# Encoder jobs of a 4-layer transformer kernel: feed-forward layers and value products placed together, residual biases added by TensorE

## The edit

In the encoder jobs, the value products of quad 1, the third and fourth quarter of the first layer and the whole second layer stand after the passes of position 29; ScalarE's column copy (`ffn_x`) moves from 25 to 24, the max transposes, their copy and their load from 34, 34, 35 to 31, 31, 32, and the second residual addition from 39 to 30. VectorE no longer adds the two biases; TensorE adds them in PSUM with one 96-row bf16 product each over the bank, from three bf16 parts that VectorE makes once per layer. A value product waits for the last of four GpSimd clears only at its last key tiles.

```diff
+                def bias_product(k):
+                    mm4(bankR[:], ones_b[0:96, :], bias_parts[0:96, k, :].unsqueeze(1).broadcast_to([96, TT, D]), stop=False)
@@ pv
-                            pe.wait_ge(future_cleared, 4 * (QUADS * (b + j) + g + 1))
+                            pe.wait_ge(future_cleared, 4 * (QUADS * (b + j) + g) + 3)
...
+                    if tiles_of_keys[-1] == TT - 1 and b + j < CLEARED:
+                        pe.wait_ge(future_cleared, 4 * (QUADS * (b + j) + g + 1))
@@ out_project
+                        if j % JOBS == 0:
+                            pe.wait_ge(bias_ready, (b + j) // JOBS + 1)
+                        bias_product(1)
@@ ffn_down
+                    if t == 0:
+                        bias_product(0)
...
-                                   start=(ft == 0), stop=(ft == FT - 1))
+                                   start=False, stop=(t == TT - 1 and ft == FT - 1))
@@ places on TensorE
-                    extras += [(lambda b, j, ft=ft: ffn_up(b, j, ft), -1, ((26, 1), (27, 1), (30, 0), (30, 0))[ft])
-                               for ft in range(FT)]
-                second = ((22, 1), (23, 1), (25, 1)) if rope_job else ((30, 0),) * 3
+                    extras += [up_at(0, 26), up_at(1, 27), quad_at(1, (0,), 29), quad_at(1, (1,), 29),
+                               up_at(2, 29), up_at(3, 29), quad_at(1, (2, 3), 29)]
+                    extras += [(lambda b, j, t=t: ffn_down(b, j, t), -1, (29, 1)) for t in range(TT)]
-                    extras += [(lambda b, j, t=t: ffn_down(b, j, t), -1, (35 + t, 1)) for t in range(TT)]
@@ places on ScalarE
-                    extras += [(ffn_x, -1, (25, 1)), (ffn_gelu, -1, (27, 1))]
+                    extras += [(ffn_x, -1, (24, 1)), (ffn_gelu, -1, (27, 1))]
@@ add_x and ffn_add on VectorE
-                    v.tensor_tensor(rows, rows, o, ALU.add).then_inc(x_added, 1)
-                    dve.wait_ge(x_added, 2 * (b + j) + 1)
...
-                        bo = fp_sb[:, FP_BO:FP_BO + D].unsqueeze(1).broadcast_to([P, TT, D])
-                        v.tensor_tensor(rows, rows, bo, ALU.add).then_inc(x_added, 1)
+                    v.tensor_tensor(rows, rows, o, ALU.add).then_inc(x_added, 2)
...
+                def split_biases(b, j):
+                    if j % JOBS == 0:
+                        ...
```

More of the change, by code:

```diff
@@ L153, in hybrid_kernel @@
         spare = sb("spare", [P, 4])
+        bias_parts = sb("bias_parts", [P, 2, D], BF16)
+        rows_of_parts = spare[0:P, 2:3]
         OT = sb("OT", [P, QUADS, T])
@@ L257, in hybrid_kernel @@
         x_added = sem("x_added")
+        bias_step = sem("bias_step")
+        bias_ready = sem("bias_ready")
         h_ready = sem("h_ready")
@@ L499, in route_ranks @@
                 if S < JOBS:
[L500 to L504, removed]
+                    pe.wait_ge(f_added, 2 * min(ROUTE + S + 2, ENC) - 1)
                 first = first_of_group(S)
@@ L627, in ot_transposes @@
                                 pe.wait_ge(table_step, 12 * group(JOBS + j - 1) + 1)
+                        if not rope_job and j >= ROUTE + 2:
+                            pe.wait_ge(slot_step, 3 * (j - ROUTE - 2) + 1)
+                            if last_of_group(j - ROUTE - 2):
+                                pe.wait_ge(table_step, 12 * group(j - ROUTE - 2) + 1)
                         if j > 0:
@@ L641, in attn_transposes @@
                     last.then_inc(attnT_made, 1)
+                def bias_product(k):
+                    mm4(bankR[:], ones_b[0:96, :], bias_parts[0:96, k, :].unsqueeze(1).broadcast_to([96, TT, D]), stop=False)
                 def out_project(b, j):
                     pe.wait_ge(attnT_ready, b + j + 1)
-                    if not rope_job and j % 4 == 0:
-                        pe.wait_ge(fpack_loaded, 4 * (b + j) + 16)
+                    if not rope_job:
+                        if j % 4 == 0:
+                            pe.wait_ge(fpack_loaded, 4 * (b + j) + 16)
+                        if j % JOBS == 0:
+                            pe.wait_ge(bias_ready, (b + j) // JOBS + 1)
+                        bias_product(1)
                     wo = bp_sb[:, 5 * D:6 * D] if rope_job else fp_sb[:, FP_WO:FP_WO + D]
                     for t in range(TT):
-                        last = mm4(bankR[:, t * D:(t + 1) * D], attnT[:, t * P:(t + 1) * P], wo)
+                        last = mm4(bankR[:, t * D:(t + 1) * D], attnT[:, t * P:(t + 1) * P], wo, start=rope_job,
+                                   stop=(rope_job or t == TT - 1))
                     last.then_inc(o_ready, 1)
@@ L699, in attention, with up_at, quad_at @@
                     extras += [(project_v, 2, (10, 1))]
+                def up_at(ft, pos):
+                    return (lambda b, j: ffn_up(b, j, ft), -1, (pos, 1))
+                def quad_at(g, kts, pos):
+                    return (lambda b, j: pv(b, j, g, kts), 0, (pos, 1))
                 if not rope_job:
-                    extras += [(lambda b, j, ft=ft: ffn_up(b, j, ft), -1, ((26, 1), (27, 1), (30, 0), (30, 0))[ft])
-                               for ft in range(FT)]
-                second = ((22, 1), (23, 1), (25, 1)) if rope_job else ((30, 0),) * 3
+                    extras += [up_at(0, 26), up_at(1, 27), quad_at(1, (0,), 29), quad_at(1, (1,), 29),
+                               up_at(2, 29), up_at(3, 29), quad_at(1, (2, 3), 29)]
+                    extras += [(lambda b, j, t=t: ffn_down(b, j, t), -1, (29, 1)) for t in range(TT)]
+                second = ((22, 1), (23, 1), (25, 1))
                 third = ((32, 1), (33, 1), (34, 1)) if rope_job else ((33, 1), (34, 1), (35, 1))
-                for g, rel, at in ((0, 0, ((14, 1), (18, 1), (19, 1))), (1, 0, second), (2, 0, third)):
-                    for n, kts in enumerate(((0,), (1,), (2, 3))):
-                        extras += [(lambda b, j, g=g, kts=kts: pv(b, j, g, kts), rel, at[n])]
+                for g, rel, at in ((0, 0, ((14, 1), (18, 1), (19, 1))), (1, 0, second if rope_job else ()), (2, 0, third)):
+                    for kts, place in zip(((0,), (1,), (2, 3)), at):
+                        extras += [(lambda b, j, g=g, kts=kts: pv(b, j, g, kts), rel, place)]
                 for n, kts in enumerate(((0,), (1,), (2, 3))):
@@ L711, in attention @@
                 extras += [(lambda b, j, t=t: ot_transposes(b, j, t), -1, (7 + 2 * t, 1)) for t in range(TT)]
-                extras += [(attn_transposes, -1, (15, 1)), (out_project, -1, (17, 1)), (max_transposes, 1, (31 if rope_job else 34, 1))]
+                extras += [(attn_transposes, -1, (15, 1)), (out_project, -1, (17, 1)), (max_transposes, 1, (31, 1))]
                 if not rope_job:
                     extras += [(ffn_xt, -1, (24, 1))]
-                    extras += [(lambda b, j, t=t: ffn_down(b, j, t), -1, (35 + t, 1)) for t in range(TT)]
                 if rope_job:
@@ L1283, in add_x @@
                     o = bankR[:].rearrange("p (t d) -> p t d", t=TT)
-                    v.tensor_tensor(rows, rows, o, ALU.add).then_inc(x_added, 1)
-                    dve.wait_ge(x_added, 2 * (b + j) + 1)
-                    if rope_job:
-                        v.tensor_copy(spare[:, 0:1], half[:, 0:1]).then_inc(x_added, 1)
-                    else:
-                        bo = fp_sb[:, FP_BO:FP_BO + D].unsqueeze(1).broadcast_to([P, TT, D])
-                        v.tensor_tensor(rows, rows, bo, ALU.add).then_inc(x_added, 1)
+                    v.tensor_tensor(rows, rows, o, ALU.add).then_inc(x_added, 2)
+                def split_biases(b, j):
+                    if j % JOBS == 0:
+                        dve.wait_ge(fpack_loaded, 4 * (b + j) + 16)
+                        ch = Chain(dve, bias_step, (b + j) // JOBS, 4)
+                        raw = fp_sb[0:96, FP_B2:FP_BO + D].rearrange("p (a c) -> p a c", c=D)[:, 0:3:2, :]
+                        rows = rows_of_parts[0:96]
+                        ch.link(v.tensor_scalar(bias_parts[0:96], raw, rows, None, ALU.mult))
+                        ch.link(v.scalar_tensor_tensor(out=raw, in0=raw, scalar=rows, in1=bias_parts[0:96],
+                                                       op0=ALU.mult, op1=ALU.subtract))
+                        v.tensor_copy(bias_parts[32:64], raw[32:64])
+                        ch.link(v.tensor_copy(bias_parts[64:96], raw[64:96]))
+                        ch.link(v.tensor_tensor(raw[64:96], raw[64:96], bias_parts[64:96], ALU.subtract))
+                        v.tensor_copy(bias_parts[64:96], raw[64:96]).then_inc(bias_ready, 1)
+                        ch.end()
                 def ffn_lns(b, j):
@@ L1302, in ffn_add @@
                     y = bankR[:].rearrange("p (t d) -> p t d", t=TT)
[L1303 to L1306, removed]
+                    v.tensor_tensor(rows, rows, y, ALU.add).then_inc(f_added, 2)
                 extras = []
@@ L1317, in attention @@
```

(7 more changed lines are left out.)

## The computation

```python
for i in range(4):                                   # L = 4 layers, 16 heads of 8, F = 512
    xn = layer_norm(x, ln1_w[i], ln1_b[i])
    q, k, v = split(xn @ Wi.T + bi)
    attn = softmax(q @ k.T / sqrt(8) + causal_alibi) @ v
    x = x + (attn @ Wo.T + bo)                       # bo: bias of the first residual
    xn = layer_norm(x, ln2_w[i], ln2_b[i])
    h = gelu(xn @ ffn1_w[i].T + ffn1_b[i])
    x = x + (h @ ffn2_w[i].T + ffn2_b[i])            # ffn2_b: bias of the second residual
```

## The kernel as it stood

| what | value |
|---|---|
| median of 3 runs | 2760.11 us |
| profiled execution, its own time | 2763.64 us |
| its span | 2761.8 us |
| TensorE busy (PE) | 2327.4 us, 84% |
| VectorE busy (DVE) | 1767.9 us, 64% |
| ScalarE busy (ACT) | 1466.0 us, 53% |
| GpSimd busy (POOL) | 910.6 us, 33% |
| mean granted TensorE clock | 0.934 |

### Its profile

One profiled execution on the slowest core, in us unless ns is written; L12 is line 12 of the kernel. 1 busy time (PEld: TensorE's weight loads), 2 busy tenths in 40 slices (PEclk: granted clock), 3 DMA queues, 4 the chain that ended last, 5 costly groups with the idle time before them and its releaser, 6 DMA issues.

```text
span 2761.8 us, 106828 instructions
## 1 busy us (share of the span) xinstructions
PE 2327.4 (84%) x46638; PEld 1451.8 (53%) x46638; DVE 1767.9 (64%) x5525; ACT 1466.0 (53%) x2646; POOL 910.6 (33%) x1037
## 2 busy tenths in 40 slices
PE   3689998989899999989989987896878888888983
PEld 1345555545555555545555544685644444446873
DVE  6877777777777777777888863322567777753112
ACT  0366666676666666676655554342234334454431
POOL 6233333333333333333333323213322332321135
PEclk9699999999999999999999988998998898989987
DMA  4253233332423333333211202375622222105764
GB/s 111 77 160 110 97 114 105 111 116 90 137 90 111 110 100 105 115 112 93 90 61 61 77 26 82 116 203 155 174 64 71 60 65 61 63 12 159 210 195 117
DMA packets 162546, 289.02 MB, mean 105 GB/s; under 512 B 28504, under 2 KB 116312, under 8 KB 160344
## 3 DMA queue, kind: packets, MB, share of 16 engines
q1 hardware_dynamic: 153696, 264.23, 31.2%
q0 software_dynamic: 8384, 17.97, 2.3%
HBM read 227.33 MB, written 95.96 MB: 117 GB/s over the span
## 4 chain that ended last, share of the span: by engine, by line
PE 57%; DVE 16%; ACT 12%; issue 6%; POOL 4%; DMA 2%; SPq 2%; another core or an unknown queue 1%; POOLq 0%; ACTq 0%; DVEq 0%
PE bank L461 22%; PE bank L614 8%; PE bank L570 8%; DVE mx L1236 5%; PE bank L750 5%; PE bank L760 5%; ACT big L841 4%; PE bank L634 3%; ACT fhT L872 2%; ACT L841 1%; POOL big L1534 1%; ACT L872 1%; PE bank L468 1%; DVE stats L923 1%
## 5 line engine op out<-in xcount | busy, mean ns | idle before, releaser
L841 ACT ACTIVATE big<-bank 128x512 f32<-128x512 f32 x1600 | 925.8, 599 | 823.3 <-PE bank L461 749.4
L1236 DVE TENSOR_REDUCE mx<-bank 128x16 f32<-128x512 f32 (+1 forms) x1440 | 905.0, 655 | 434.4 <-PE bank L578 395.6
L461 PE MATMUL bank<-QS,KS 99*32 99x512 bf16 (+3 forms) x10240 | 652.4, 310 | 53.3 <-ACT big L841 36.6
L570 PE MATMUL bank<-KS,QS 96*32 96x288 bf16 (+15 forms) x10240 | 588.3, 292 | 89.0 <-DVE mx L1236 54.9
L1534 POOL TENSOR_SCALAR_AFFINE_SELECT big<-big 128x768 f32<-128x768 f32 (+1 forms) x416 | 264.3, 659 | 694.9 <-ACT big L841 694.9
L614 PE MATMUL bank<-big,V 128*9 128x512 f32 (+3 forms) x5120 | 440.7, 443 | 12.7 <-POOL big L1534 6.7
L570 PEld LDWEIGHTS bank<-KS,QS 96*32 96x32 bf16 x10240 | 244.1, 98 | 361.7 <-issue 157.2
L461 PEld LDWEIGHTS bank<-QS,KS 99*32 99x32 bf16 x10240 | 221.5, 99 | 222.0 <-ACT big L841 98.7
L578 PE MATMUL bank<-mask_a,ident_b 128*32 128x64 bf16 (+1 forms) x5760 | 306.6, 196 | 11.8 <-issue 11.7
L909 ACT ACTIVATE big<-bank,big 128x256 f32<-128x256 f32 x368 | 150.9, 470 | 273.9 <-PE bank L750 223.6
L750 PE MATMUL bank<-big 128*128 128x256 f32 x736 | 187.9, 401 | 31.0 <-ACT big L894 15.3
(11 more groups left out here) (216 smaller groups left out, 2919.1 us busy)
## 6 DMA issues: line engine op xcount, KB each, us to landing
big<-e_pack SPq DMA_DIRECT2D x92, 578.0 KB
QS<-part_scr SPq DMA_DIRECT2D x480, 96.0 KB
KS<-part_scr SPq DMA_DIRECT2D x480, 96.0 KB
part_scr<-parts SPq DMA_DIRECT2D x80, 384.0 KB
x_rows<-in_alibi SPq DMA_DIRECT2D x47, 384.0 KB, 5.1
y_rows<-in_alibi SPq DMA_DIRECT2D x47, 384.0 KB, 5.6
big<-x_rows SPq DMA_DIRECT2D x92, 128.0 KB
y_rows<-big SPq DMA_DIRECT2D x92, 128.0 KB
```

Of the source, the lines that this page charges most:

```text
L461: last = mm(out[c:c + 32], stationary[:, c:c + 32], moving, start=start, stop=stop)
L570: mm(bk[h * SUB:(h + 1) * SUB, col:col + w], Q[0:ROW_MAX, 4 * quad + h, i * SUB:(i + 1) * SUB], K[0:ROW_MAX, 4 * quad + h, 0:w], start=(co ...
L841: A(dst, src, ACT.Exp).then_inc(exp_done, 1)
L1236: v.tensor_reduce(mx[:, quad, k, 0:w], src, axis=AX.X, op=ALU.max).then_inc(a_used, 1)
```

## Measured

Run time went down by 1.4%.

The change makes the kernel faster: 2720.11 us (median of 7 runs) against 2761.35 us (8 runs of the kernel before beside them), ratio 0.9855 with a 95% interval of 0.9835 to 0.9875, about 41 us. The profiled execution has a span of 2711.6 us (before: 2761.8 us); TensorE is busy 2332.6 us (before 2327.4), VectorE 1738.3 (1767.9), ScalarE 1461.4 (1466.0).

What follows compares the result with a forecast made beforehand. TensorE was taken to bound the encoder, its idle time being all to win: 24 jobs at 3.0 us plus 8 at 1.5 give 84 us at best, less some 10 us, so 2686 us, 8 in 10 between 2658 and 2730.

Steps and rivals of the forecast that it cites:

- GELU wait: Second part of the first layer: two value products before the GELU wait fill it, 1.25 us a job saved.
- Column copy: Before the first layer: the copy no longer stands behind an exponential, so TensorE's 0.77 us wait a job goes.
- The second layer covers the table load and the exponentials: After the GELUs: four stretches of about 0.85 us save 0.66 us; a new 0.25 us wait for the fourth GELU.
- The bias addition off VectorE's path: From first residual to transposes: dropping VectorE's 0.69 us addition saves 0.7 us; two TensorE bias products cost 0.46 us.
- The earlier release of the value products: Value products in each encoder job: their earlier release may give 0.3 us.
- 1.5 us in each of the routing jobs: Last 8 jobs, where routing loads VectorE: a gain of 1.5 us each instead of 3.0 us.
- The strongest way to a slower time: Positions 30 to 38: VectorE's 9.4 us against TensorE's 7.5 brings waits back, bias products on top: 2775 us.
- new small waits: Over the whole kernel: new small waits should take some 10 us of the 84 us gain at best.

## Looking back

### Why the prediction was right in direction and too large in size

The prediction said 2686 us, in a range of 2658 to 2730 us; the kernel took 2720 us. The main cause of the outcome is as it was forecast: TensorE bounds the encoder, and moved work of its own now fills waits of its own for ScalarE. TensorE's idle time in an encoder job fell from 4.13 to 1.63 us, the job from 47.77 to 45.60 us. With the moves alone, and the biases left on VectorE, the kernel was even faster, 0.9777 of the time before against 0.9855, so the moves carry all of the gain. Of the 2.50 us of idle time that a job lost, 1.08 us were a wait for a GELU and 0.77 us the wait for ScalarE's column copy. The forecast gain of 74 us came out as 41 us: inside the range, but near its slow end, and by terms that the sum had wrong or did not have. Point by point:

- **GELU wait, 1.25 us to be filled by two value products, with 0.25 us left for the fourth GELU.** As forecast: 0.17 us of wait is left. No run moved the value products alone; the 1.25 us wait stands in both measured kernels where they are behind it, and in none where they are in front.
- **Column copy, 0.77 us.** Right in mechanism; its wait of 0.77 us is gone, and the move is worth somewhat more: with the copy put back behind the exponential a job took 0.97 us longer and the kernel 2746 us.
- **The second layer covers the table load and the exponentials, 0.66 us saved.** The mechanism was right, the size wrong. With the second layer put back at positions 35 to 38 alone, TensorE waited 1.84 us behind the table load in each job, the steady job took 46.1 us, or 47.4 where the granted clock fell behind that wait, instead of 45.60, and the kernel took 2748 us. But the waits for exponentials did not fall to zero, as the sum had it. Of the two waits of 0.33 us one is gone and the other stands as 0.31 us; a new one of 0.54 us stands where the second layer left, behind ScalarE's next `OT` copy, and is absent with the second layer put back; and one of 0.17 us is new, which the biases alone bring too. Together they rose from 0.65 to 1.02 us a job. This is the term of the sum that was mis-sized: taken as 0.66 saved, measured 0.37 lost. It makes 1.0 us of difference a job, by which the forecast 3.0 us became 2.17; smaller terms went the other way by 0.2 us. Only VectorE's load in these positions was added up (and no wait for maxima came of it), not ScalarE's.
- **The bias addition off VectorE's path, 0.7 us saved, two products 0.46 us paid.** The wait for the maxima did vanish, 0.68 us, and TensorE's busy time grew by 0.33 us. Yet the moves alone gave a job of 45.73 us against 45.60: beside the moves the biases bring 0.13 us, not 0.24, since TensorE then waits for exponentials instead.
- **The earlier release of the value products, 0.3 us saved.** The wait of 0.3 us for GpSimd's clears is gone. It is also gone with the biases alone moved, where the release is as before, and with the moves alone; the term's size is right, its cause is not settled.
- **The turn of a layer was left out.** The sum counted what is done in every job and not the split of the biases, which is done once per layer. It is 3.4 us of VectorE work in front of a normalisation; TensorE waits 2.84 us for it, and behind that wait its granted clock falls to 1.2 GHz in some turns. Three turns cost 2.9, 5.9 and 4.6 us, together 13.4 us. With the biases split only once all turns took 45.6 us. The 0.13 us a job above, some 3 us in 24 jobs, do not pay for this, so the biases are a loss: moved to TensorE alone, they made the kernel 12 us slower (1.0045).
- **1.5 us in each of the routing jobs, 12 us in all.** Measured: nothing, 360.4 us in both. Over the last six intervals TensorE's busy time rises from 317.9 to 320.3 us and its idle time falls from 42.5 to 40.2 us, now more for normalisations and maxima in place of GELUs. Since a second execution of the changed kernel took 368.1 us over the same jobs, at a mean granted clock of 0.90 where the first had 0.92, the size of what the change does there is not settled. No run separated the cause.

The sum as measured: 24 x 2.17 = 52 us less, 13.4 us more at the turns, nothing from routing, which leaves 39 us. That this is so near the 41 us of the medians is in part luck: the two profiled executions differ by 50.2 us, 4.0 before the first table load, 37.5 in the 24 intervals and 8.8 behind the encoder's last load, where the executions scatter. The forecast had another 10 us for new small waits. The strongest way to a slower time, that VectorE's crowding at positions 30 to 38 brings the waits back in full, did not come: no wait for maxima is left.

### What to carry to other kernels

When work is moved out of a stretch to fill a wait elsewhere, add up every other engine's load in the stretch that it leaves: there an engine that was covered can be waited for, here ScalarE behind an `OT` copy, 0.54 us a job. Count also what a change does once per layer, where it stands in that engine's order and who waits behind it: 3.4 us of VectorE at three turns cost 13.4 us, where the steady jobs won 52. Removing work from an engine is worth what its waiter then no longer waits, and where the waiter goes on to wait for a third engine that is little: two additions of 0.69 us a job were worth 0.13 us beside the moves, and 0.43 us without them.

### What the runs showed of the hardware

A short wait of TensorE in a stretch that is otherwise full can be followed by a lower clock, and the same wait in the same kernel may or may not. After 2.84 us of waiting the granted clock stayed at 1.00 in one turn of a layer and was 0.50 for almost 7 us in another, and these turns cost 2.93 and 5.93 us. With the second layer put back, after a wait of 1.84 us once a job, some jobs took 46.1 us at 1.00 throughout and others 47.4 us with a stretch at 0.50. With the moves alone, two waits of 0.67 and 0.40 us stood 1.3 us apart in each job: most took 45.73 us at 1.00, and two took 47.2 us with about 3 us at 0.50. The steady jobs of the changed kernel, whose longest wait is 0.54 us, stayed at 1.00; so did those of the kernel before, with waits of 1.25, 0.77 and 0.68 us in each. So the length of the longest wait alone does not tell whether the clock falls. The Trainium skill, page "TensorE: Matmul & The Clock Gate", section "What's actually happening", says that the gate passes either half or all of the clock's pulses, 1.2 or 2.4 GHz, by how busy TensorE has been of late; the stretches at 0.50 and at 1.00 agree, and the values between are of windows that hold both. In the changed kernel a wait of 2.84 us cost from about its own length to about twice it (2.93 to 6.1 us, six turns in two executions); with the moves alone the lower clock cost 1.5 us behind two waits of 1.07 us together.
